# Normalising the attention of a graph network: accumulator turned in place, denominators in groups, sum with the input on GpSimd

## What was changed

- The copies of `acc` and `den` fall away; TensorE turns slices of `acc` and `den` themselves.
- The denominators of 12 blocks of 128 nodes (four chunks) are turned into one of two PSUM banks, and VectorE takes count and inverses for all 12 in one set of three instructions, before every fourth chunk.
- One product over 384 columns takes the place of three over 128, and stands between the reciprocal and the shift of an older chunk in VectorE's order.
- The sum with x moves from VectorE to GpSimd.
- The loop of three chunks becomes straight code for all steps, on all engines.

The diff, without the ends of ScalarE's part, where the value of one wait is written in another way:

```diff
@@ -1596,13 +1596,15 @@
 def normalise_attention(nc, mem, x_rows, out_rows):
 
 
+
     with ExitStack() as ctx:
         sem = semaphores(nc, ctx, "n_")
         sb = lambda n, *shape: sb_in(nc, ctx, f"n_{n}", [P, *shape])
-
-        sumsT, x_in, r, x_new = (sb(n, 3, CHUNK) for n in ("sumsT", "x_in", "r", "x_new"))
-        den_in = sb_in(nc, ctx, "n_den_in", [HEADS + 1, 3, CHUNK])
-        inverse = sb("inverse", 3, 3 * HEADS)
+        GROUP = 12
+        blocks = NP // P
+
+        x_in, r, x_new = (sb(n, 3, CHUNK) for n in ("x_in", "r", "x_new"))
+        inverse = sb("inverse", blocks, HEADS)
         stats, mean_var = sb("stats", 3, 3, 6), sb("mean_var", 3, 3, 2)
         std, rstd, shift, eps_sb = sb("std", 3, 3), sb("rstd", 3, 3), sb("shift", 3, 3), sb("eps", 1)
         eps_ready = sem("eps_ready")
@@ -1613,29 +1615,28 @@
         combined, stats_ready, var_ready = sem("combined"), sem("stats_ready"), sem("var_ready")
         std_ready, rstd_ready, shift_ready, x_ready = (sem(n) for n in ("std_ready", "rstd_ready", "shift_ready", "x_ready"))
 
-        sp_steps, dve_steps, pe_steps = sem("sp_steps"), sem("dve_steps"), sem("pe_steps")
         ps_turned = [mem.bank[i][:, 0:CHUNK] for i in range(3)]
-        ps_den = mem.bank[3]
+        ps_den = [mem.bank[3 + i] for i in range(2)]
         block = ctx.enter_context(nc.Block())
         by_tile = lambda ap: ap.rearrange("p (k f) -> p k f", k=3)
         rows_of = lambda table, c: table.rearrange("(c k p) f -> c p k f", k=3, p=P)[bass.ds(c, 1), :, :, :].rearrange("o p k f -> (o p) k f")
+
+        def chunks(step):
+            for s in range(CHUNKS + 4):
+                step(s, s // 3, s % 3, lambda l, s=s: 0 <= s - l < CHUNKS)
 
         @block.sync
         def _(sp):
             def step(s, i, m, on):
                 if on(0):
                     wait(sp, combined, s - 2)
-                    sp.sem_inc(sp_steps, 1)
-                    nodes = bass.ds(s * CHUNK, CHUNK)
-                    sp.dma_start(sumsT[:, m, :], mem.acc[:, nodes]).then_inc(loaded[m], 16)
-                    sp.dma_start(den_in[:, m, :], mem.den[:, nodes]).then_inc(loaded[m], 16)
                     sp.dma_start(by_tile(x_in[:, m, :]), rows_of(x_rows, s)).then_inc(loaded[m], 16)
                 if on(4):
                     c, slot = s - 4, (m - 4) % 3
                     sp.wait_ge(x_ready, c + 1)
                     sp.dma_start(rows_of(out_rows, c), by_tile(x_new[:, slot, :])).then_inc(stored[slot], 16)
 
-            pipeline(sp, CHUNKS, 4, 3, step, peel=7)
+            chunks(step)
             for n in range(3):
                 sp.wait_ge(stored[n], 16 * (CHUNKS // 3))
 
@@ -1644,12 +1645,34 @@
             nc.vector.memset(eps_sb[:, :], EPS).then_inc(eps_ready, 1)
 
             def step(s, i, m, on):
+                if on(0) and s % 4 == 0:
+
+                    g, first = s // 4, 3 * s
+                    n = min(GROUP, blocks - first)
+                    dve.wait_ge(den_ps, g + 1)
+                    heads = ps_den[g % 2][:, 0:16 * n].rearrange("p (k h) -> p k h", h=16)
+                    nc.vector.tensor_copy(mem.count[:, first:first + n], heads[:, :, HEADS])
+                    nc.vector.tensor_scalar(inverse[:, first:first + n, :], heads[:, :, 0:HEADS], TINY, None, ALU.max).then_inc(den_read, 1)
+                    dve.wait_ge(den_read, g + 1)
+                    nc.vector.reciprocal(inverse[:, first:first + n, :], inverse[:, first:first + n, :]).then_inc(inverse_ready, 1)
                 if on(3):
 
                     c, slot = s - 3, (m - 3) % 3
                     dve.wait_ge(std_ready, c + 1)
                     wait(dve, x_ready, c - 2)
                     nc.vector.reciprocal(rstd[:, slot, :], std[:, slot, :]).then_inc(rstd_ready, 1)
+                if on(1):
+
+                    c, slot = s - 1, (m - 1) % 3
+                    dve.wait_ge(turned_ps, c + 1)
+                    wait(dve, x_ready, c - 2)
+                    dve.wait_ge(inverse_ready, c // 4 + 1)
+                    by_head = lambda ap: ap.rearrange("p (k d h) -> p k d h", k=3, h=HEADS)
+                    nc.vector.tensor_tensor(by_head(r[:, slot, :]), by_head(ps_turned[slot]),
+                                            inverse[:, 3 * c:3 * c + 3, :].unsqueeze(2).to_broadcast([P, 3, DH, HEADS]),
+                                            ALU.mult).then_inc(scaled_ready, 1)
+                if on(3):
+                    c, slot = s - 3, (m - 3) % 3
                     dve.wait_ge(rstd_ready, c + 1)
                     nc.vector.scalar_tensor_tensor(shift[:, slot, :], mean_var[:, slot, :, 0], -1.0, rstd[:, slot, :],
                                                    ALU.mult, ALU.mult).then_inc(shift_ready, 1)
@@ -1660,59 +1683,43 @@
                     for k in range(3):
                         last = nc.vector.bn_stats(stats[:, slot, k, :], r[:, slot, k * D:(k + 1) * D])
                     last.then_inc(stats_ready, 1)
+                    dve.wait_ge(stats_ready, c + 1)
+                    wait(dve, shift_ready, c - 2)
+                    for k in range(3):
+                        last = nc.vector.bn_aggr(mean_var[:, slot, k, :], stats[:, slot, k, :])
+                    last.then_inc(var_ready, 1)
+
+            chunks(step)
+
+        @block.gpsimd
+        def _(pool):
+            def step(s, i, m, on):
                 if on(1):
-
                     c, slot = s - 1, (m - 1) % 3
-                    dve.wait_ge(den_ps, c + 1)
-                    dve.sem_inc(dve_steps, 1)
-                    heads = ps_den[:, 0:3 * 16].rearrange("p (k h) -> p k h", k=3)
-                    nc.vector.tensor_copy(mem.count[:, bass.ds(3 * c, 3)], heads[:, :, HEADS])
-                    nc.vector.tensor_scalar(inverse[:, slot, :].rearrange("p (k h) -> p k h", k=3), heads[:, :, 0:HEADS],
-                                            TINY, None, ALU.max).then_inc(den_read, 1)
-                    dve.wait_ge(den_read, c + 1)
-                    nc.vector.reciprocal(inverse[:, slot, :], inverse[:, slot, :]).then_inc(inverse_ready, 1)
-                    dve.wait_ge(turned_ps, c + 1)
-                    wait(dve, x_ready, c - 2)
-                    dve.wait_ge(inverse_ready, c + 1)
-                    for k in range(3):
-                        tile = slice(k * D, (k + 1) * D)
-                        last = nc.vector.tensor_tensor(
-                            r[:, slot, tile].rearrange("p (d h) -> p d h", h=HEADS),
-                            ps_turned[slot][:, tile].rearrange("p (d h) -> p d h", h=HEADS),
-                            inverse[:, slot, k * HEADS:(k + 1) * HEADS].unsqueeze(1).to_broadcast([P, DH, HEADS]), ALU.mult)
-                    last.then_inc(scaled_ready, 1)
-                    dve.wait_ge(scaled_ready, c + 1)
-                    nc.vector.tensor_tensor(r[:, slot, :], r[:, slot, :], x_in[:, slot, :], ALU.add).then_inc(combined, 1)
-                if on(2):
-                    d, d_slot = s - 2, (m - 2) % 3
-                    dve.wait_ge(stats_ready, d + 1)
-                    wait(dve, shift_ready, d - 2)
-                    dve.sem_inc(dve_steps, 1)
-                    for k in range(3):
-                        last = nc.vector.bn_aggr(mean_var[:, d_slot, k, :], stats[:, d_slot, k, :])
-                    last.then_inc(var_ready, 1)
-
-            pipeline(dve, CHUNKS, 4, 3, step, peel=7)
+                    pool.wait_ge(loaded[slot], 16 * (c // 3 + 1))
+                    pool.wait_ge(scaled_ready, c + 1)
+                    nc.gpsimd.tensor_tensor(r[:, slot, :], r[:, slot, :], x_in[:, slot, :], ALU.add).then_inc(combined, 1)
+
+            chunks(step)
 
         @block.tensor
         def _(pe):
             def step(s, i, m, on):
-                if on(1):
-
-                    c, slot = s - 1, (m - 1) % 3
-                    pe.wait_ge(loaded[slot], 48 * (i + (m - 1) // 3 + 1))
-                    wait(pe, combined, c - 2)
-                    for k in range(3):
-                        last = nc.tensor.transpose(ps_turned[slot][:, k * P:(k + 1) * P], sumsT[:, slot, k * P:(k + 1) * P], mem.ident[:, :])
-                    last.then_inc(turned_ps, 1)
-                    wait(pe, den_read, c)
-                    pe.sem_inc(pe_steps, 1)
-                    for k in range(3):
-                        last = nc.tensor.transpose(ps_den[:, 16 * k:16 * k + HEADS + 1], den_in[:, slot, k * P:(k + 1) * P],
+                if on(0) and s % 4 == 0:
+
+                    g, first = s // 4, 3 * s
+                    wait(pe, den_read, g - 1)
+                    for k in range(min(GROUP, blocks - first)):
+                        last = nc.tensor.transpose(ps_den[g % 2][:, 16 * k:16 * k + HEADS + 1], mem.den[:, (first + k) * P:(first + k + 1) * P],
                                                    mem.ident[0:HEADS + 1, 0:HEADS + 1])
                     last.then_inc(den_ps, 1)
-
```

(12 more changed lines are left out.)

## What the kernel has to compute

```python
h = X @ W_in + b_in
q = (h @ Wq + bq).reshape(N, DH, NH) * DH ** (-0.5)     # N = 12500, DH = 16, NH = 8
k = (h @ Wk + bk).reshape(N, DH, NH)
v = (h @ Wv + bv).reshape(N, DH, NH)
score = jnp.einsum('edh,edh->eh', q[rows], k[cols])
m = jax.ops.segment_max(score, rows, num_segments=N)
p = jnp.exp(score - m[rows])
denom = jax.ops.segment_sum(p, rows, num_segments=N)
attn = p / denom[rows]
out = jax.ops.segment_sum(attn[:, None, :] * v[cols], rows, num_segments=N)
...
x = _layernorm(x + attention, axis=-1)     # eps = 1e-5
```

## The kernel as it stood

| | |
|---|---|
| time, median of 3 | 10574.16 us (10571.42 to 10574.8) |
| time of the profiled execution | 10592.18 us, its span 10590.4 us |
| VectorE busy, whole span | 5936.0 us (56%) |
| GpSimd busy, whole span | 7687.7 us (73%) |
| the stage: first transfer to the last activation's start | 2277.49 to 2401.6 us |
| VectorE busy from 2290 to 2390 us | 81.18 us |
| ScalarE busy from 2290 to 2390 us | 44.86 us |
| GpSimd busy from 2290 to 2390 us | 0.00 us |
| DMA engines, mean share from 2290 to 2390 us | 0.55, at 169 GB/s |
| TensorE's granted clock from 2290 to 2390 us | 0.50 |

### Its profile

The page is one execution under the profiler, slowest core; times in us unless marked ns, Lnnn a source line. Parts: engine busy times, 40 slices in busy tenths (PEclk is TensorE's granted clock), DMA queues, the critical chain, the costliest instruction groups (busy, mean ns, idle before and its releaser), DMA issues. The chain is left out here.

```text
span 10590.4 us, 140652 instructions
## 1 busy us (share of the span) xinstructions
PE 6963.2 (66%) x27547; PEld 5124.8 (48%) x27548; DVE 5936.0 (56%) x15588; ACT 1831.2 (17%) x4286; POOL 7687.7 (73%) x8067
## 2 busy tenths in 40 slices
PE   5777777755655666656666665666666656666665
PEld 3666666643434444445555555444444434444443
DVE  6777777774465444457777776333333334444444
ACT  1333333333333333311111111000000000000000
POOL 3777777736777777767777775777777767777776
PEclk8888888865555555567777777555555555555555
DMA  5555555543334333333333332222222222222222
GB/s 180 142 142 142 142 143 142 142 134 88 106 83 112 95 93 92 92 80 91 91 92 92 92 92 74 60 63 62 63 63 62 63 58 65 67 65 67 66 65 65
DMA packets 848935, 986.72 MB, mean 93 GB/s; under 512 B 365626, under 2 KB 612502, under 8 KB 848553
## 3 DMA queue, kind: packets, MB, share of 16 engines
q0 software_dynamic: 284416, 637.53, 22.7%
q1 hardware_dynamic: 497497, 313.61, 10.8%
q10 hardware_dynamic: 66640, 32.13, 1.1%
HBM read 886.30 MB, written 63.62 MB: 90 GB/s over the span
## 5 line engine op out<-in xcount | busy, mean ns | idle before, releaser
L436 POOL DMA_INDIRECT c_rows<-rows,idx x3152 | 2982.5, 946 | 1044.9 <-issue 904.4
L1454 PE MATMUL bank<-c_onehot,c_rows 128*128 128x128 f32 x6304 | 2471.7, 496 | 1404.9 <-DMA c_rows<-rows,idx 1263.2
L1414 DVE TENSOR_TENSOR acc<-acc,bank 128x128 f32 x4816 | 1389.8, 289 | 3341.2 <-PE bank L1454 2826.3
L1454 PEld LDWEIGHTS bank<-c_onehot,c_rows 128*128 128x128 f32 x6304 | 1577.0, 311 | 2307.2 <-DMA c_rows<-rows,idx 1783.8
L436 POOL DMA_INDIRECT w_rows<-rows,idx x1664 | 1614.8, 970 | 667.9 <-issue 505.4
L436 POOL DMA_INDIRECT kv<-kv_rows,idx x1664 | 1576.9, 948 | 657.5 <-issue 496.4
L436 POOL DMA_INDIRECT m_rows<-rows,idx x1576 | 1501.4, 953 | 506.7 <-issue 468.6
L1454 PE MATMUL bank<-w_onehot,w_scaled 128*128 128x128 f32 x3328 | 1268.3, 494 | 845.7 <-ACT w_scaled L1430 784.0
L1454 PEld LDWEIGHTS bank<-w_onehot,w_scaled 128*128 128x128 f32 x3328 | 825.3, 310 | 1291.1 <-ACT w_scaled L1430 1115.5
L1430 ACT ACTIVATE w_scaled<-w_rows,w_weight 128x128 f32<-128x128 f32 x1664 | 663.1, 401 | 1423.6 <-DMA w_rows<-rows,idx 1062.2
L1555 PE MATMUL bank<-ident,m_rows 128*128 128x128 f32 x1576 | 436.8, 331 | 596.2 <-DMA m_rows<-rows,idx 588.1
(11 more groups left out here) (275 smaller groups left out, 6897.2 us busy)
## 6 DMA issues: line engine op xcount, KB each, us to landing
rel_wide<-rel_flat SPq DMA_DIRECT2D x208, 256.0 KB
w_a<-in_attr SPq DMA_DIRECT2D x208, 256.0 KB
m_resets<-short_start_pos SPq DMA_DIRECT2D x197, 256.0 KB
c_rows<-rows,idx POOLq DMA_INDIRECT x3152, 2.5
kv<-kv_rows,idx POOLq DMA_INDIRECT x1664
w_rows<-rows,idx POOLq DMA_INDIRECT x1664, 2.5
m_rows<-rows,idx POOLq DMA_INDIRECT x1576, 2.5
q_win<-q_rows SPq DMA_DIRECT2D x208, 64.0 KB
```

What stands on the lines that cost most here:

```text
L436: pool.indirect_dma_start(ring[:, slot, :], None, table, bass.IndirectOffsetOnAxis(ap=mem.idx[:, slot:slot + 1], axis=0)).then_inc(gathers ...
L1414: nc.vector.tensor_tensor(window, window, mem.bank[bank][:, k % 4 * P:(k % 4 + 1) * P], ALU.add).then_inc(added, 1)
L1454: nc.tensor.matmul(mem.bank[bank][:, k % 4 * P:(k % 4 + 1) * P], source, onehot[:, m % 2, k, :], start=True, stop=True).then_inc(sums_read ...
```

## Expected

VectorE was taken to set the stage's pace, then a ring of VectorE and ScalarE: 30 us from the period, perhaps 2 at the start, less 2 to 4 for unrolled code and uneven steps, giving 10,545 us, range 10,533 to 10,559.

## Measured

Run time stayed within half a per cent, down by 0.41%.

| | before | changed |
|---|---|---|
| time, median of 6 | 10574.48 us (10571.42 to 10580.37) | 10534.36 us (10531.88 to 10534.86) |
| ratio of the times | | 0.9959 (95% interval 0.9949 to 0.9970) |
| span of the profiled execution | 10590.4 us | 10532.8 us |
| stage: VectorE's first instruction to its first in the next layer | 2277.51 to 2405.19, 127.68 us | 2271.62 to 2356.84, 85.22 us |
| of it up to the first product | 6.23 us | 2.65 us |

The change made the kernel 40 us faster by the medians, and the stage became 42.5 us shorter, 39.1 of them in the period of a chunk. The profiled spans lie 57.6 us apart, because that execution of the kernel before was 18 us above its median; the other 15 us are spread ahead of the stage and behind it, where both kernels run the same code.

The account below looks back on a forecast made before the run.

Parts of the forecast that it names:

- Where the time would come from: Only the attention-normalising stage, some 125 of 10,574 us: 33 chunks at one period each, plus a little at its start.
- The period of a chunk: Shift to shift in mid-stage, set by VectorE: from 3.53 us to about 2.6, so 30 us over 32 periods.
- a ring of VectorE and ScalarE: Shift, three activations, square root, reciprocal, shift: 1.89 us without a product, plus about 0.5 for it and 0.2 for denominators.
- What made it: Work leaving VectorE in each chunk: the sum, one fixed cost of the product, three of four rounds of denominators.
- The start: First product, 6 us into the stage after a load that falls away: perhaps 2 us more gained.
- 2 to 4 us against it for straight code and uneven steps: A loss of 2 to 4 us set against the gain, for unrolled code and uneven steps.
- Transfers only as load: In the stage, transfers overlap, so shedding two of the four only removes load.
- GpSimd's sum off the ring: The sum on GpSimd takes 1.7 us, with nearly a whole period before the statistics read it.
- The case for slower, GpSimd as the pace: GpSimd's sum paces the stage's chunks at 4.5 us each: 32 us more, 10,606 us; chance of slower 0.03.

## Looking back

### Why the prediction was right or wrong

**Where the time would come from: right.** The prediction put the whole gain into the stage's 33 chunks and a little into its start. The stage became 42.5 us shorter (127.68 to 85.22 us) and the kernel 40 us faster, 10574.48 to 10534.36 us.

**The period of a chunk: right in kind, mis-sized.** The period is the time from one chunk to the next on VectorE, 3.53 us in the kernel before. It was said that a ring of VectorE and ScalarE would be left, 1.89 us without the product, plus about 0.5 for the product, plus 0.2 for the denominators: 2.6 us. Measured were 2.25 us in ordinary steps and 2.49 in every fourth, which takes a group of denominators; 2.307 on average. This is the term that failed: (2.6 - 2.307) x 32 is 9.4 us. The product added 0.36 us and not 0.5, since it stands between the reciprocal and the shift that needs it. Without it these lie 0.21 us apart only for waiting on one another; with it, 0.11 to the product and 0.47 from there to the shift. The denominators added (2.49 - 2.25) / 4, 0.06 us and not 0.2, since three quarters of their round fit into the wait for the root.

**What made it: taken for less work, in fact the order of the work.** The prediction listed what VectorE sheds: the sum, two products' fixed cost, three rounds of denominators in four. The main cause is another, the order in which VectorE takes its instructions. With every one of these instructions given back to VectorE, but in the new order, the kernel took 10543.42 us, and the period was 2.55 us, against 3.53 in the kernel before: 34.9 of the stage's 42.5 us remained, 31.3 of them in the period, so the work shed was worth 7.6. In the old order VectorE waited for the square root (0.75 us from the statistics to the reciprocal, 0.23 when other work stands there), and the shift, the products and the sum each stood behind the instruction whose result they need, at 0.15 to 0.19 us more apiece than with another instruction between. The sum, given back to VectorE alone, shows it by itself: in the wait for the root it cost no ordinary step anything (2.25 us, kernel 10539.34 us), directly behind the product 0.67 us of every ordinary step (10556.43 us). Denominators taken for each chunk cost nothing (10532.93 us). Filling the wait alone, in the kernel before, with the second half of the statistics moved directly behind the first, was not enough: 10574.06 us against 10578.69, a ratio of 0.9996 (0.9986 to 1.0005). The two halves became a new dependent pair, at 0.82 to 0.92 us where it was 0.59 from the first to the next instruction, and in the loop another 0.14 us went by ahead of the denominators. The new order also came with straight code and with sums turned in place, and their shares are not parted from it in full. The copy of the accumulator costs 6 us beside the changed kernel where TensorE's queue is arranged for it. The whole new order was not run in the loop: the loop cost 0.07 us a step in the kernel before (3.53 us, and 3.46 in its straight steps), but some 0.2 with the statistics moved (3.47 and 3.22 to 3.25), which over 33 chunks would be 2 to 7 us (an estimate from these steps).

**The start: too small.** Perhaps 2 us were allowed for the load that falls away; the first product came 2.65 us into the stage and not 6.23, 3.6 us earlier.

**2 to 4 us against it for straight code and uneven steps: not found.** While a product stood in them the steps ran at 2.25 and 2.49 us, and straight steps were the shorter ones wherever both kinds were measured.

**Transfers only as load: true of the old period, not of the new one.** It was said that shedding two of four transfers only removes load, as they overlap. In the kernel before VectorE waited for TensorE once, 5.5 us at the stage's start, so there the transfers were indeed hidden. With the copy of the accumulator put back into the changed kernel it took 10552.65 us, 18 more, though undisturbed steps stayed at 2.25 us: TensorE's turning of the denominators stood behind a chunk whose transfers had not landed, and VectorE waited eight times, 14.0 us in all. With the denominators turned ahead of that chunk it was 10540.74 us. Most of the price was a queue's order, as a transfer's landing time set when the instructions behind it could go.

**GpSimd's sum off the ring: right.** 1.7 us were assumed, and nearly a whole period to spare; it took 0.996 us, and VectorE waited for it once, 0.7 us, for the first chunk. The Trainium skill, "GPSIMD Engine Reference", section "Elementwise — side-by-side cycle accounting", gives about 2.6 cycles an element at 1.2 GHz for a two-input sum, and a dispatch on top. By that an estimate for 384 elements is 0.83 us and the dispatch; the trace has 0.996 us, which fits, though no run here measures the dispatch by itself. The case for slower, GpSimd as the pace, did not come up.

**The number.** 10,545 us was predicted, in 10,533 to 10,559. The median is 10534.36 us, just inside; by the ratio, 0.9959 of 10574.16 us, it is 10530.8 us, below the range. The errors all went the same way: 9.4 us in the period, 1.6 at the start, and the 2 to 4 us set against the gain that did not come, 13 to 15 in all.

### What to carry to other kernels

Lay out an engine's queue as start-to-start pitches, not as busy times: an instruction right behind its producer, and an idle stretch in front of a result from another engine, are slots for work that is independent, and work put there can be free. Undoing one part of a change tells what it is worth in the new arrangement only: the sum and the denominators each cost little or nothing to undo, as both fell into the same wait; with the three products as well it was 7.6 us. When a ring of two engines is left, measure what a new member adds to its pitches, since it may fill a gap that the ring paid for anyway.

### What the runs showed of the hardware

- On VectorE an instruction that does not need its predecessor's result started about 0.07 to 0.1 us before that one ended (product 0.56 us, shift 0.47 behind its start). One that waits for it started 0.03 us or more behind the end: 0.67 us from a product of 0.56 to the sum on it, 0.41 from a reciprocal of 0.30 to the product on it. The followers differ in kind as well as in what they wait for, and the same pair with and without the wait was not run.
- The same pair was not always the same: from the first to the second half of the statistics it was 0.70 us in the changed kernel and 0.82 to 0.85 us in the straight steps of the kernel before with the order changed. The latter has a count of steps between the two, which the former lacks; whether that is the reason was not tried.
- A sum of two operands over 128 x 384 floats took 0.996 us on GpSimd and 0.558 on VectorE, and the two ran side by side without VectorE's instructions growing (the first half of the statistics 279 ns a piece, 280 before).
